# A six-node attention cell and a Mamba/expert layer: float32 scores over 32-row groups in place of bfloat16 parts stacked along the rows

### What is the reference?

```python
# L0_ffn_ref: six attention nodes, each with 8 heads of 16 columns; every node takes its queries from the one before
for c in range(NUM_NOD):
    nsrc = min(c + 1, MAX_PREV)
    snode = c - nsrc
    eq, ek, ev = (lind + nsrc - 1, lind, lind + nsrc // 2)
    in_q, in_k, in_v = (c - 1, snode, snode + nsrc // 2)
    q = ew[c, 0] * (nodes[in_q] @ We[eq] + be[eq])
    k = ew[c, 1] * (nodes[in_k] @ We[ek] + be[ek])
    v = ew[c, 2] * (nodes[in_v] @ We[ev] + be[ev])
    o = _mha(q, k, v, Wq[c], Wk[c], Wv[c], Wo[c])      # scores of 256 x 256 per head, softmax over the keys
    nodes[c] = act_w[c] * o + q
# the whole
xn = _layernorm(x)
x = x + encoder_block(xn) + cell(xn)                   # 16-head attention with a position bias, and the six nodes above
xn = _layernorm(x)
x = x + mamba_and_ffn(xn) + top2_of_8_experts(xn)
```

### What was edited?

Queries and keys stay float32. Each head takes 32 rows (16 used), four heads lie above one another in the 128 rows, and a score matmul multiplies one group of 32 rows. The keys have -1 in row 16 of their group, and the reduced row maxima are added by TensorE into row 16 of the queries, in the PSUM bank where the queries still lie; ScalarE then copies the queries out a second time. So the matmuls that subtract the maxima, the split into parts, the selector matmuls and the round trip of the keys through DRAM fall away. The weights of node 0 and of each later node come as one packed array, and those of the late stages in three. Keys and values are computed in two steps from node 1 on, instead of by folded weights. In the second layer the decays lie in PSUM, only the first of eight state products is VectorE's, three pairs of state terms instead of six are added ahead of TensorE's sum, the softplus goes by halves, the first two expert halves take SiLU straight from PSUM, and the root that z needs is taken apart from the other. The list of all stages has a new order, with 16 idle matmuls at the start and other places for those within. The diff is cut to its core:

```diff
--- before.py
+++ after.py
...
-ROWS_B = BW * len(STACK_Q)
-ROWS_A = 96
-K_BLOCKS = sum(part is not None for part in STACK_K)
+GROUPS = P // 32
+SETS_B, SETS_A = BH // GROUPS, AH // GROUPS
+MAX_ROW = 16
...
 POS_N, POS_R = D // AW, 24
 RING = 3
 PAIRS = NS // 2
-STATE_RING, DECAY_RING = 4, 3
-VECTOR_PAIRS = (0, 1, 3, 5)
+STATE_RING, DECAY_RING = 4, 2
+VECTOR_PAIRS = (0,)
 POOL_PAIRS = tuple(k for k in range(PAIRS) if k not in VECTOR_PAIRS)
-ADD_PAIRS = (1, 2, 4, 5, 6, 7)
-EARLY = 0
...
+        da = strips[:, :].rearrange("p (a c j t) -> p a c j t", a=DECAY_RING, c=CH, j=2)
         hb = sb("hb", [P, 3, CH, 2, L])
         hb_ring = [hb[:, i, :, :, :] for i in range(3)] + [out_sb[:, :, :].rearrange("p c (j t) -> p c j t", j=2)]
...
 
-            first = [(raw_wk[:, 0, :], t["b_wk"][:, 0, :]), (raw_wv[:, 0, :], t["b_wv"][:, 0, :]), (raw_wo[:, 0, :], t["b_wo"][:, 0, :]), (raw_weq[:, 0, :], t["b_weq"][:, 0, :])]
-            more = [(raw_wq[:, 1:, :], t["b_wq"][:, 1:, :]), (raw_wk[:, 1:, :], t["b_wk"][:, 1:, :]), (we_lo[:, 1:, :], t["b_we_t"][:, 1:16, :]), (we_hi, t["b_we_t"][:, 16:, :]),
-                    (raw_wv[:, 1:, :], t["b_wv"][:, 1:, :]), (raw_wo[:, 1:, :], t["b_wo"][:, 1:, :]), (raw_weq[:, 1:, :], t["b_weq"][:, 1:, :])]
-            tabled = [(raw_rel, t["rel_bias"]), (onehot, t["onehot"]), (a_neg[:, :, :], t["a_log"])]
-            rest = [(rows[:, :, :], t["rows"].partition_broadcast(P)),
-                    (raw_end, t["row_end"].partition_broadcast(P)), (raw_ff, t["row_ff"].partition_broadcast(P)), (raw_misc, t["a_w12"]),
-                    (raw_dtt, t["dt_t"]), (raw_dtw, t["dt_w"])]
-            late = [(sel[:, :].bitcast(U16), t["sel"]),
-                    (lower[:, :, :], t["lower"].rearrange("a b -> (a b)").partition_broadcast(P)),
-                    (w_in[:, :, :], t["w_in"]), (w_bc[:, :, :], t["w_bc"]),
-                    (w_out[:, :, :], t["w_out"]), (w_f1[:, :, :], t["w_f1"]), (w_f2[:, :, :], t["w_f2"]),
-                    (w_rt[:, :], t["w_rt"]), (w_conv[:, :, :], t["conv"].partition_broadcast(P))]
-            assert (len(first), len(more), len(tabled), len(rest), len(late)) == (N_FIRST[0], N_MORE, N_TABLE, N_LOADS, N_LATE)
             sp.dma_start(x_in[:, :, :], t["x"][0].rearrange("(a p) d -> p a d", p=P)).then_inc(x_loaded.of(0), 16)
-            for dst, src in first:
-                sp.dma_start(dst, src).then_inc(s_first, 16)
+            sp.dma_start(first_pack[:, 0:FIRST_CUT], t["b_first"][:, 0:FIRST_CUT]).then_inc(s_first, 16)
+            sp.dma_start(first_pack[:, FIRST_CUT:KEYS_CUT], t["b_first"][:, FIRST_CUT:KEYS_CUT]).then_inc(s_keys, 16)
+            sp.dma_start(first_pack[:, KEYS_CUT:], t["b_first"][:, KEYS_CUT:]).then_inc(s_rest, 16)
             sp.dma_start(waq[:, :, :], t["a_w"]).then_inc(s_load_a, 16)
-            for dst, src in more:
-                sp.dma_start(dst, src).then_inc(s_more, 16)
-            for dst, src in tabled:
-                sp.dma_start(dst, src).then_inc(s_table, 16)
-            for dst, src in rest:
-                sp.dma_start(dst, src).then_inc(s_load, 16)
+            sp.dma_start(packs[1], t["b_pack"][:, 0, :]).then_inc(s_pack[0], 16)
+            for c in range(2, NODES):
+                sp.dma_start(packs[c], t["b_pack"][:, c - 1, :]).then_inc(s_pack[c - 1], 16)
+            sp.dma_start(hot_pack[:, :], t["hot"]).then_inc(s_table, 16)
+            sp.dma_start(side_pack[:, :], t["side"]).then_inc(s_load, 16)
+            sp.dma_start(raw_dt, t["dt"]).then_inc(s_load, 16)
 
             def late_loads(b, k):
-                for dst, src in late[3 * k:3 * k + 3]:
-                    sp.dma_start(dst, src).then_inc(s_late, 16)
+                first, end = start_of(LATE, LATE_CUTS[k]), (start_of(LATE, LATE_CUTS[k + 1]) if k + 1 < N_LATE else sum(LATE.values()))
...
-            def k_write(b, c):
-                sp.wait_ge(*k3_done.at(b, c))
-                if c >= 2:
-                    sp.wait_ge(k_stacked[c % 2], c // 2 * K_BLOCKS * 16)
-                sp.dma_start(k_scr[c % 2].rearrange("i h d x -> (h d) i x"), k_parts[:, c % 2, :, :]).then_inc(k_written[c % 2], 16)
-
-            def k_stack_(b, c):
-                sp.wait_ge(k_written[c % 2], (c // 2 + 1) * 16)
-                if c >= 2:
-                    strips_ready(sp, b, "score", "B", UNITS_B * (c - 1) - 1)
-                else:
-                    sp.wait_ge(s_pad_b, 1)
-                for block, part in enumerate(STACK_K):
-                    if part is not None:
-                        sp.dma_start(k_stack["B"][block * BW:(block + 1) * BW, c % 2, :, :], k_scr[c % 2, part].rearrange("h d x -> d h x")).then_inc(k_stacked[c % 2], 16)
...
+
+
+            warm = idle[:, :].unsqueeze(1).to_broadcast([P, 4, P])
 
             def busy(o, *stage):
                 for _ in range(BUSY[stage]):
-                    pe.matmul(o[:, 0:BH * 2 * BW], ident_bf[:, :], head_twice[:, :, :], start=True, stop=True)
+                    pe.matmul(o[:, 0:4 * P], idle[:, :], warm, start=True, stop=True)
...
+            def fold_k(b, c):
+                pack_here(c, s_keys)
+                if c:
+                    node_input(b, PLAN[c][1][1])
+                    o = take(b, ("fold_k", c))
+                    pe.matmul(o[:, 0:L], raw_w(c, "we_k"), nt[:, PLAN[c][1][1], :], start=True, stop=True).then_inc(s_ps, 1)
+                    return
+                o = take(b, ("fold_k", c))
+                pe.matmul(o[:, 0:D], raw_w(c, "we_k"), real_columns(raw_w(c, "wk")), start=True, stop=True)
...
             def queries(b, c):
                 o = take(b, ("q", c))
                 busy(o, "q", c)
                 node_input(b, c)
-                folded(b, c)
-                pe.matmul(o[:, 0:L], wmq[:, c, :], nt[:, c, :], start=True, stop=True).then_inc(s_ps, 1)
+                pe.wait_ge(*fold_q_done.at(b, c))
+                padded(c)
+                for i in range(SETS_B):
+                    mm = pe.matmul(o[:, i * L:(i + 1) * L], wmq[:, c, i * P:(i + 1) * P], nt[:, c, :], start=(i == 0), stop=(i == SETS_B - 1))
+                mm.then_inc(s_ps, 1)
 
 
             def keys(b, c):
-                nk = PLAN[c][1][1]
-                node_input(b, nk)
-                folded(b, c)
+                node_input(b, PLAN[c][1][1])
+                pe.wait_ge(*fold_k_done.at(b, c))
+                padded(c)
                 o = take(b, ("k", c))
-                pe.matmul(o[:, 0:L], wmk[:, c, :], nt[:, nk, :], start=True, stop=True).then_inc(s_ps, 1)
+                for i in range(SETS_B):
+                    if c:
+                        mm = pe.matmul(o[:, i * L:(i + 1) * L], raw_w(c, "wk")[:, i * P:(i + 1) * P], e_k[:, c, :], start=True, stop=True)
+                    else:
+                        mm = pe.matmul(o[:, i * L:(i + 1) * L], wmk[:, i * P:(i + 1) * P], nt[:, 0, :], start=True, stop=True)
+                mm.then_inc(s_ps, 1)
 
...
-            def q_stack_(b, c, half):
-                o = take_strips(b, "q_stack", c, half)
-                if c == 0:
-                    pe.wait_ge(s_bf16, 16 * N_BF16)
-                busy(o, "q_stack", c, half)
-                for quadrant, part in enumerate(STACK_Q[0::2]):
-                    pe.wait_ge(*(q1_done, q2_done, q3_done)[part].at(b, c))
-                    n = min(2, len(STACK_Q) - 2 * quadrant)
-                    for h in range(BH // 2):
-                        head = head_twice[:, half * BH // 2 + h, 0:n * BW]
-                        mm = pe.matmul(o[32 * quadrant:32 * quadrant + n * BW, h * L:(h + 1) * L], head, q_parts[:, part, :], start=True, stop=True)
-                mm.then_inc(s_strips, 1)
-
...
             def maximum(b, kind, u):
                 o = take_strips(b, "max", kind, u)
                 busy(o, "max", kind, u)
-                stacked(b, kind, u)
-                for h in range(UNIT):
-                    for qc in range(HALVES):
-                        mm = pe.matmul(o[:, (2 * h + qc) * L:(2 * h + qc + 1) * L], head_of(q_stack, kind, u, h, qc * P, P), head_of(k_stack, kind, u, h, 0, L), start=True, stop=True)
+                if kind == "B":
...
+                    pe.wait_ge(*arranged.at(b, 1))
+                for qc in range(HALVES):
+                    for h in range(UNIT):
+                        mm = pe.matmul(o[:, (2 * h + qc) * L:(2 * h + qc + 1) * L], head_of(q_heads, kind, u, h, qc * P, P), head_of(k_heads, kind, u, h, 0, L), start=True, stop=True)
                 mm.then_inc(s_strips, 1)
...
             def max_rows_(b, kind, u):
-                o = take(b, ("rows", kind, u))
-                busy(o, "rows", kind, u)
-                pe.wait_ge(*max2_done[kind].at(b, u))
+                pair, columns = u // 2 % 2, slice(0, 2 * UNIT * 32)
+                if kind == "A":
+                    pair = u % 2
+                    o = take(b, ("rows", kind, u))[:, 0:L]
+                    pe.wait_ge(*top_done[kind].at(b, 2 * u + 1))
+                else:
```

(97 more changed lines are left out.)

684 lines of the change are left out of this document (340 added, 344 removed).

### Where does the old version spend its time?

How to read it: one execution, slowest core, us unless ns; L and a number is a source line. 1 busy time by engine, 2 the same in 40 slices (tenths; PEclk the granted TensorE clock), 3 DMA queues, 4 the chain that set the end, 5 groups by cost and what they waited for, 6 DMA issues and landing times.

```text
span 275.4 us, 4469 instructions; the slowest of 8 cores (269.0 to 275.4 us)
## 1 busy us (share of the span) xinstructions
PE 218.3 (79%) x1641; PEld 151.0 (55%) x1641; DVE 155.6 (57%) x334; ACT 121.1 (44%) x222; POOL 48.3 (18%) x43
## 2 busy tenths in 40 slices
PE   0468899876985999789999976779977639749995
PEld 0454676663552457556666544447855325517895
DVE  2634655477137743595038456606399898973333
ACT  1044125323442356444583642530859543891600
POOL 4701000000000000100000023002152247992100
PEclk9995559995797599999999999999979795998999
DMA  4983641531343669830002200018000000000200
GB/s 107 288 217 112 70 23 56 98 68 32 37 83 74 183 198 264 252 95 8 0 2 87 40 0 0 2 12 297 0 0 0 0 2 0 0 1 0 79 0 19
DMA packets 44500, 19.33 MB, mean 70 GB/s; under 512 B 27792, under 2 KB 40736, under 8 KB 44480
## 3 DMA queue, kind: packets, MB, share of 16 engines
q1 hardware_dynamic: 43328, 18.73, 27.9%
q10 hardware_dynamic: 1152, 0.33, 0.6%
HBM read 16.56 MB, written 2.49 MB: 69 GB/s over the span
## 4 chain that ended last, share of the span: by engine, by line
issue 27%; PE 25%; DVE 17%; SPq 15%; DMA 8%; POOL 5%; ACT 2%; DVEq 0%; POOLq 0%
DMA a_neg<-in_a_log 5%; SPq L560 4%; DVE hb L1558 3%; SPq L566 3%; PE strips L1056 3%; DMA w_conv<-in_conv 3%; DVE row_max_B L1410 2%; SPq L608 2%; PE ps L1056 2%; PE strips L837 2%; PE strips L817 2%; PE strips L793 2%; SPq L553 2%; PE strips L838 2%; POOL hb L1738 2%
## 5 line engine op out<-in xcount | busy, mean ns | idle before, releaser
L1174 ACT ACTIVATE probs<-strips 128x1024 f32<-128x1024 f32 x32 | 32.3, 1015 | 18.9 <-PE strips L838 18.7
L1410 DVE TENSOR_REDUCE row_max_B<-strips 128x4 f32<-128x1024 f32 x24 | 29.3, 1222 | 8.2 <-PE strips L817 7.9
L837 PE MATMUL strips<-q_stack_b,k_stack_b 112*128 112x256 bf16 x96 | 26.5, 306 | 3.7 <-ACT max_rows_B L1166 1.4
L838 PE MATMUL strips<-max_rows_B,minus_max 128*128 128x256 bf16 x96 | 26.4, 306 | 0.0
L1000 PE MATMUL attn_out<-hb,ident 128*128 128x512 f32 x14 | 10.9, 884 | 14.0 <-POOL hb L1738 10.2
L817 PE MATMUL strips<-k_stack_b,q_stack_b 112*128 112x256 bf16 x96 | 17.9, 327 | 4.5 <-DVE row_max_B L1410 2.5
L1166 ACT ACTIVATE max_rows_B<-ps 4x256 bf16<-4x256 f32 x24 | 8.8, 370 | 23.7 <-PE ps L826 23.6
L1410 DVE TENSOR_REDUCE row_max_A<-strips 128x4 f32<-128x1024 f32 x8 | 9.8, 1221 | 11.6 <-PE strips L817 11.6
L1558 DVE TENSOR_TENSOR_SCAN hb<-da,hb 128x1024 f32<-128x1024 f32 x6 | 15.5, 2592 | 1.2 <-POOL hb L1730 1.2
L837 PEld LDWEIGHTS strips<-q_stack_b,k_stack_b 112*128 112x128 bf16 x96 | 10.6, 111 | 9.5 <-issue 3.5
L817 PEld LDWEIGHTS strips<-k_stack_b,q_stack_b 112*128 112x128 bf16 x96 | 9.6, 113 | 10.1 <-DVE row_max_B L1410 3.6
(11 more groups left out here) (310 smaller groups left out, 490.3 us busy)
## 6 DMA issues: line engine op xcount, KB each, us to landing
pos<-t_scr SPq DMA_DIRECT2D x16, 192.0 KB
k_stack_b<-k_scr SPq DMA_DIRECT2D x36, 64.0 KB, 2.3
w_e<-in_w_e SPq DMA_DIRECT2D x8, 256.0 KB, 7.1
probs<-in_w_e SPq DMA_DIRECT2D x8, 256.0 KB, 5.9
k_scr<-k_parts SPq DMA_DIRECT2D x6, 192.0 KB, 3.1
work<-in_b_we_t SPq DMA_DIRECT2D x1, 960.0 KB, 9.8
t_scr<-table_row SPq DMA_DIRECT2D x16, 32.0 KB, 3.0
w_f<-in_w_f SPq DMA_DIRECT2D x2, 256.0 KB, 5.6
```

Source lines behind the costliest of these rows:

```text
L837: pe.matmul(to, head_of(k_stack, kind, u, h, kc * P, P), head_of(q_stack, kind, u, h, 0, L), start=True, stop=False)
L838: mm = pe.matmul(to, minus_max[:, h:h + 1].to_broadcast([P, P]), max_rows[kind][:, u % MAX_RING, :], start=False, stop=True)
L1174: act.activation(heads.rearrange("p h a b -> p (h a b)"), strip_half(b, "score", kind, u), ACT.Exp).then_inc(s_exp, 1)
L1410: dve.tensor_reduce(out=top.rearrange("p q h -> p h q"), in_=strip_half(b, "max", kind, u).rearrange("p (h q t) -> p h q t", h=UNIT, q=HAL ...
```

### What were the times without the change?

| | |
|---|---|
| time, median of 3 runs | 277.24 us (275.99 to 278.42) |
| span of the profiled execution, slowest core | 275.4 us |
| spans of all cores | 269.0 to 275.4 us |
| mean granted TensorE clock of the slowest core | 0.895 |
| PE, DVE, ACT, POOL busy in the span | 218.3, 155.6, 121.1, 48.3 us |
| PE busy in 25 to 165 us (parts of the first layer) | 123.2 of 140 us |
| DVE busy in the same stretch | 75.0 us |
| ACT busy in the same stretch | 61.6 us |
| PE, DVE, ACT, POOL busy in 200 to 260 us (second layer) | 44.1, 48.7, 37.4, 31.2 of 60 us |

### Did it help?

New time over old: 0.7807, so faster.

The kernel after takes 215.34 us (median of four runs, 215.13 to 217.15), the kernel before 276.62 us on the same chips (274.56 to 278.42): a ratio of 0.7807, 95% interval 0.7755 to 0.7859, 61 us less. Some executions show a lower granted clock on the cores of one die and last longer; ratios and intervals here leave them out. The profiled execution spans 213.3 us on its slowest core and 212.4 to 213.3 over all eight.

A forecast was written before the change was run, and what follows sets the result against it. The prediction took the chain of six nodes, with TensorE behind it, as the path up to about 187 us, then some 88 us of second layer; 10 + 10 + 20 + 5 = 45 us less gave 232 us, range 211 to 256.

The forecast's parts named there:

- the third term: First layer's nodes: the matmuls that subtract the maxima, 26.2 us, go; 20 us of TensorE's saving counted on the path.
- Node 0 gets 10 us: Start of node 0, queries at 18.2 us to first score matmul at 30.1: 10 us less, with one more copy of 0.5.
- Nodes 1 to 5 get 10 of 15 us: Input to first score matmul in five later nodes: 3 us less each, 15 in all, perhaps 10 on the path.
- TensorE's own work: Nodes: 26 us of maxima-subtracting matmuls and the selector matmuls go, TensorE no longer fills the stretch; 20 us less.
- Two groups of 32 rows overlap: Nodes' float32 score matmuls: if two 32-row groups overlap, 192 at 0.19 us are 37 us against 44.
- The rival: Nodes' 32-row matmuls do not overlap, cost 74 us, the clock falls, time near 281 us; slower by over 1% 0.07.
- The second layer gives 5 us: Second layer, some 88 us: fewer operations on VectorE and GpSimd, 5 us less.

### Why the time fell, and where the prediction was right and wrong

The kernel after takes 215.3 us, 61 us less than 276.6. The prediction was 232 us with a range of 211 to 256, so the direction was right and the time lay inside the range, 17 us below the forecast. Of its four terms, 10 + 10 + 20 + 5 us, one failed and three were too small: the two traces show 17.6 at the start, 21.4 ahead of the later nodes' scores, 8.7 (net) in the stretches that held the matmuls of the third term, and 14.3. That the sum came as near as it did is partly luck, as the term that was too large made up for part of the others.

**The main cause is that splitting, stacking and the trip through DRAM are gone from the way to each node's scores: 39.0 of the 62.1 us between the two profiled spans lie ahead of the nodes' first score matmuls, 32.1 of them behind node 0's queries and the later nodes' inputs, and waits put back there cost more than their own length.** With the trip of the keys through DRAM put back for node 0 alone the kernel took 236.2 us, 20.9 more: 12.3 us of waiting, and the rest from TensorE at half speed behind it (on a core of the same run whose clock came back sooner, the last node was 14.6 us late and not 21.1). With a chain of copies like the old splitting and stacking put ahead of the scores of nodes 1 to 5, it took 246.5 us, 31.2 more, of which 13.5 us were TensorE's direct waits. The second largest part is the second layer: with its old division of the state pairs the kernel took 227.3 us, 12.0 more. The three were not put back together; their sum of 64 us is a little over the gain, perhaps because each meets an order made for its absence.

- *Node 0 gets 10 us from the missing split, trip and stacking.* Right: from the copy of its queries to its first score matmul it took 11.9 us before and takes 1.2, 10.7 less. What the term left out is another 7.0 us ahead of that copy. Of these 3.75 lie ahead of the node's input (copied at 11.54 us before, 7.79 after), since two VectorE operations that normalize it took 4.54 us before and 0.60 after; before, GpSimd's memsets lay beside them, after, they begin behind them, and no run changed this alone. The other 3.2 lie between input and queries, where TensorE had the second attention's projections ahead of the queries (13.65 to 16.6 us) and now has them behind. The normalizing operations, before and after:

```profile
6.09 4.54 DVE L1371 TENSOR_SCALAR xn<-x_in,mv_prep,rstd_prep 128x128 f32<-128x128 f32 x2 [0.89 <-POOL rstd_prep L1682]
...
5.78 0.60 DVE L1351 TENSOR_SCALAR xn<-x_in,mv_prep,rstd_prep 128x128 f32<-128x128 f32 x2 [0.88 <-POOL rstd_prep L1685]
```

- *Nodes 1 to 5 get 10 of 15 us from the missing stacking, as the other attention fills the rest.* Right in mechanism, mis-sized: the ways from input to first score matmul fell from 35.5 to 14.1 us, and 13.5 us of them put back cost 31.2. The price of 3 us a node was read from node 5, the shortest but one of the five (5.8 us; nodes 2 to 4 had 7.8 to 8.3), and with the waits put back the other attention's matmuls did not fill them.
- *TensorE's own work, 26 us of matmuls that subtract the maxima, frees 20 us.* This is the step that failed. With those matmuls taken out of the kernel before, and nothing else, it took some 2 us less (273.6 and 275.1 us beside 275.6 to 277.5). In the kernel after, the stretches in which they lay, from a node's first score matmul to the next node's input, are only 8.7 us shorter in all, with whatever else moved into or out of them, and not shorter in nodes 3 to 5. TensorE was busy for 123 of 140 us before, and yet it was not the bound: with less work it had more gaps and a lower clock (0.869 to 0.896 on the eight cores, 0.895 to 0.935 in the kernel before), and the time hardly moved.
- *Two groups of 32 rows overlap, 0.19 us a matmul.* The overlap is real, and the size nearly right, in part by luck: the 192 score matmuls of the nodes take 43.7 us, 0.23 each. The 0.384 us that was halved is one record, and a float32 matmul is two; against that, four groups overlap where two were counted. Eight matmuls take 1.16 us over four groups and 3.71 in one.
- *The rival: without overlap the score matmuls cost 74 us, the clock falls, and the time is near 281 us.* With all heads in one group of rows the kernel took 401.7 us, so the danger was real and its price too low by 121 us: the nodes' score matmuls took 155.6 us and all of them 205.0, at a mean clock of 0.66 on that core. At the upper level 192 of them at 0.46 us would be an estimated 89 us; the clock and the second attention's matmuls are the rest.
- *The second layer gives 5 us.* Right in direction, mis-sized: 88.4 to 74.1 us. The new division of the pairs is worth 12.0 in the new order. The traces show another difference: before, VectorE's scan (both operands in SBUF) and GpSimd's operations slowed each other down, and after, with the decays in PSUM, they do not. Before:

```profile
233.35 6.34 DVE L1558 TENSOR_TENSOR_SCAN hb<-da,hb 128x1024 f32<-128x1024 f32 x2
...
234.30 3.25 POOL L1738 TENSOR_TENSOR hb<-hb 128x512 f32<-128x512 f32 x1
```

And after:

```profile
178.17 4.46 DVE L1541 TENSOR_TENSOR_SCAN hb<-strips,hb 128x1024 f32<-128x1024 f32 x2
...
179.99 1.26 POOL L1737 TENSOR_TENSOR out_sb<-out_sb 128x512 f32<-128x512 f32 x1
...
181.21 2.36 POOL L1729 TENSOR_TENSOR hb<-nt,e_k 128x1024 f32<-128x1024 f32 x1
```

Two scans took 6.34 us beside GpSimd before and 4.46 after; an addition of two 128 x 512 tiles took 3.25 us there (1.27 where it ran alone, 1.26 after). Not every pair slowed both: another scan before took 2.28 us while the addition beside it took 3.18. The Trainium skill's "GPSIMD Engine Reference", section "1. Specifications", lists GpSimd's SBUF interfaces as shared with VectorE, with contention for VectorE instructions that have two SBUF inputs. The trace agrees: the scan has two SBUF inputs before, at 3.17 us each, and one after, at 2.23. What this alone is worth was not tried; with the decays in PSUM but the old division of the pairs, the scans and the products with C still took 40.0 us, against 38.6 before and 31.8 after.

What the clock did by itself: kept up in node 0 of the kernel before, with idle matmuls, it changed nothing (ratio 1.0004, 0.9963 to 1.0045), and the kernel after without its idle matmuls still took only about 222 us. So in the kernel after, which TensorE fills, the clock makes a wait dearer, while in node 0 of the kernel before it was not what held up the time; for the later nodes this was not tried.

Left open: how much of the first layer's remaining 8.7 us (47.8 less 17.6 and 21.4, rounded) is the clock, TensorE's work, the keys or the order of the second attention; and what the packed loads, keys and values in two steps and the new order of the stages are worth by themselves, none of which was changed alone.

### What carries over to other kernels?

A high busy share does not make an engine the bound: take its work away in a copy of the kernel and see whether the time moves, before a change is priced by that work. Count the steps from one stage's output to the first matmul of the next, each hop over another engine or a DMA queue, and price a gap in TensorE's work at more than its length where TensorE is otherwise full: here 2.3 times in the chain of nodes, 1.7 times at the start (1.1 on a core whose clock came back sooner). Small contractions in float32 can stand in for split bfloat16 if neighbouring matmuls lie in different groups of 32 rows: the nodes' scores kept TensorE busy for 43.7 us here and for 44.1 in bfloat16 parts; with one group the same kernel took 401.7 us.

### What did the runs show of the hardware that was not expected?

- The granted clock fell to its lower level while the trace shows TensorE busy without a gap, when all score matmuls used one group of 32 rows: mean 0.66 to 0.73 on the eight cores, with TensorE busy for 98% of the span on the slowest. With the same matmuls spread over four groups it was at the upper level throughout.
- Behind a gap of 12.25 us the upper level came back only between 46 and 47 us on the slowest core, though TensorE was busy in full from 25 us on; on two of the eight cores it was back by 30 us, on the other six between 44 and 47; behind the 3.3 us wait ahead of node 5's scores it was at the lower level from about 144 to past 165 us.
- Eight float32 score matmuls of two units in four row groups take 1.16 us, four of one unit in two groups 1.13 us; exchanging the order within a unit changes neither (1.17 and 1.14).
